# One stream of expert tiles across group borders, with the input transposed three tiles ahead

**Trace summary.** The page is one execution under the profiler, slowest core; times in us unless marked ns, Lnnn a source line. Parts: engine busy times, 40 slices in busy tenths (PEclk is TensorE's granted clock), DMA queues, the critical chain, the costliest instruction groups (busy, mean ns, idle before and its releaser), DMA issues.

```text
span 1137.3 us, 28208 instructions
## 1 busy us (share of the span) xinstructions
PE 812.4 (71%) x10145; PEld 680.0 (60%) x10145; DVE 732.3 (64%) x1310; ACT 734.9 (65%) x1554; POOL 466.6 (41%) x429
## 2 busy tenths in 40 slices
PE   3433189697876778788786888778786887887743
PEld 2221177676665666667675677667675675766641
DVE  5665067587857277577766767677765777675625
ACT  3434078686866577775776867776766786877520
POOL 5016520304751264521674083351763274441155
PEclk9999989898988678788898987989896988898955
DMA  7415526677585647859395867749493957758674
GB/s 251 151 31 124 103 53 137 115 142 125 155 141 116 102 88 141 147 126 126 101 181 122 135 122 140 123 125 123 116 171 91 156 104 142 132 131 124 133 97 97
DMA packets 300712, 143.32 MB, mean 126 GB/s; under 512 B 151651, under 2 KB 278307, under 8 KB 300067
## 3 DMA queue, kind: packets, MB, share of 16 engines
q1 hardware_dynamic: 273699, 80.68, 44.2%
q0 software_dynamic: 12544, 31.48, 10.7%
q10 hardware_dynamic: 14336, 29.37, 9.2%
HBM read 65.28 MB, written 57.28 MB: 108 GB/s over the span
## 4 chain that ended last, share of the span: by engine, by line
ACT 21%; PE 19%; DVE 15%; issue 12%; POOL 11%; DMA 11%; SPq 7%; ACTq 2%; DVEq 1%; POOLq 0%
PE ps_h L668 6%; DVE xy L1506 6%; POOL got L1327 4%; ACT hid L1102 4%; PE ps_f L683 4%; DMA k_rows<-states 3%; PE ps_a L758 2%; DVE xy L1686 2%; POOL sqx L1274 2%; POOL rows_in L1311 2%; POOL xn L1327 2%; SPq L527 2%; ACT sqx L1013 2%; ACT L1102 2%; DMA sqy<-sqx 2%
## 5 line engine op out<-in xcount | busy, mean ns | idle before, releaser
L1274 POOL TENSOR_TENSOR sqx<-sqx,sqy 128x512 f32<-128x512 f32 x64 | 98.0, 1557 | 463.3 <-ACT sqy L1014 365.4
L668 PE MATMUL ps_h<-turned,w_up 128*128 128x128 f32 x1248 | 208.0, 318 | 87.2 <-ACT turned L1095 70.5
L668 PEld LDWEIGHTS ps_h<-turned,w_up 128*128 128x128 f32 x1248 | 180.6, 222 | 122.8 <-ACT turned L1095 92.5
L1102 ACT ACTIVATE hid<-ps_h,w_up 128x128 f32<-128x128 f32 x624 | 180.2, 379 | 80.2 <-PE ps_h L668 52.7
L683 PE MATMUL ps_f<-w_res,hid 128*128 x1248 | 191.8, 303 | 5.5 <-ACT turned L1095 3.3
L683 PEld LDWEIGHTS ps_f<-w_res,hid 128*128 128x128 f32 x1248 | 175.8, 217 | 12.8 <-issue 10.8
L1327 POOL DMA_INDIRECT got<-rows_out,row_of x104 | 118.1, 1135 | 98.7 <-DMA rows_out<-turned 64.2
L1311 POOL DMA_INDIRECT rows_in<-xn,row_of x128 | 132.7, 1036 | 38.6 <-issue 38.3
L758 PE MATMUL ps_a<-k_rows,q_rows 128*32 128x16 f32 x4096 | 101.2, 247 | 43.1 <-DMA k_rows<-states 39.3
L758 PEld LDWEIGHTS ps_a<-k_rows,q_rows 128*32 128x32 f32 x4096 | 98.5, 209 | 45.8 <-DMA k_rows<-states 40.8
L1755 DVE COPY w_up<-w_res 128x516 f32 x156 | 82.7, 547 | 55.8 <-ACT hid L1102 32.3
(11 more groups left out here) (250 smaller groups left out, 1527.1 us busy)
## 6 DMA issues: line engine op xcount, KB each, us to landing
states<-xy ACTq DMA_DIRECT2D x32, 512.0 KB
k_rows<-states SPq DMA_DIRECT2D x128, 128.0 KB
x_tile<-rows_in SPq DMA_DIRECT2D x156, 64.0 KB, 2.8
rows_out<-turned SPq DMA_DIRECT2D x156, 64.0 KB
q_rows<-states SPq DMA_DIRECT2D x128, 64.0 KB
sqy<-sqx POOLq DMA_DIRECT2D x16, 448.0 KB, 4.3
sqy<-sqx POOLq DMA_DIRECT2D x16, 384.0 KB, 3.2
rows_in<-v_rows SPq DMA_DIRECT2D x2, 2496.0 KB, 10.2
```

The source lines that it names most:

```text
L668: last = nc.tensor.matmul(ps_h[:, c, :], w_up[:, n % WS, c * P:(c + 1) * P], turned[:, x_turn(n) % FS, 0, :], start=True, stop=True)
L1102: act.activation(hid[:, n % 2, c, :], ps_h[:, c, :], ACT.Gelu, bias=w_up[:, n % WS, HID + c:HID + c + 1]).then_inc(hidden_ready.sem, 1)
L1274: pool.tensor_tensor(out_, a, b, op).then_inc(sig.sem, 1)
```

**Old kernel.**

| what | value |
|---|---|
| time, median of 3 runs | 1137.66 us (1126.71 to 1140.32) |
| the profiled execution's own time | 1139.05 us |
| its span | 1137.3 us |
| TensorE (PE) busy | 812.4 us, 71% of the span |
| ScalarE (ACT) busy | 734.9 us, 65% |
| VectorE (DVE) busy | 732.3 us, 64% |
| GpSimd (POOL) busy | 466.6 us, 41% |
| mean granted TensorE clock | 0.87 of full speed |
| chain that ended last, by engine | ACT 21%, PE 19%, DVE 15%, issue 12%, POOL 11%, DMA 11%, SP queue 7% |

**Reference program.**

```python
def _L0_ffn_ref(x, Wg, W1, b1, W2, b2):
    x_flat = x.reshape(-1, Cc)
    scores = x_flat @ Wg
    topk_scores, topk_idx = jax.lax.top_k(scores, K)          # K = 2 of E = 8
    topk_w = jax.nn.softmax(topk_scores, axis=-1)
    cw = (jax.nn.one_hot(topk_idx, E, dtype=x.dtype) * topk_w[..., None]).sum(axis=1)
    y = jnp.zeros_like(x_flat)
    for e in range(E):
        h = jax.nn.gelu(x_flat @ W1[e] + b1[e], approximate=False)   # 128 -> 512
        out_e = h @ W2[e] + b2[e]                                     # 512 -> 128
        y = y + cw[:, e:e + 1] * out_e
    return y.reshape(Bb, Tt, Cc)
...
xn = _layernorm(x, axis=-1)
x = x + _L0_attn_ref(xn, ...) + _L0_ffn_ref(xn, ...)
```

**Change tried.** The 156 tiles become one stream: the transpose of a tile is issued three tiles ahead (`XA = 3`) in place of two, across the groups' borders, and the pipeline is filled once, at tile 0. Loads run eight tiles ahead over the borders too, except where the slot comes free in or before the step that scatters the tile's group; those are loaded at the start of the step after. The first step has nine tiles in place of ten, and the later steps share one more.

```diff
+XA = 3
-FIRST_TILES = 10
+FIRST_TILES = 9
...
-    step_tiles = {0: [None] * (10 - FIRST_TILES)}
+    step_tiles = {}
...
         def x_turn(n):
-            return n // TILES * (TILES + 2) + n % TILES
+            return n
+
+        def loaded_late(m):
+            g = m // TILES
+            scatter_step = -1 if g == 0 else g * GROUP - 2
+            if m < XT:
+                return 0
+            return scatter_step + 1 if tile_step[m - XT] <= scatter_step else None

         def y_turn(n):
-            return x_turn(n) + 2
+            return x_turn(n) + XA
...
-            def open_group(k, at):
-                for n in step_tiles.get(k, [])[at:at + 1]:
-                    if n % TILES == 0:
-                        for m in range(XT):
-                            load_rows(n + m)
+            def load_deferred(k):
+                for m in range(NTILES):
+                    if loaded_late(m) == k:
+                        load_rows(m)

             def tile_rows(k, at):
                 for n in step_tiles.get(k, [])[at:at + 1]:
-                    s = n % TILES
                     store_tile(n)
-                    if s + XT < TILES:
+                    if n + XT < NTILES and loaded_late(n + XT) is None:
                         load_rows(n + XT)
-                open_group(k, at + 1)
...
-                open_group(k, 0)
+                load_deferred(k)
...
-            def open_group(k, at):
-                for n in step_tiles.get(k, [])[at:at + 1]:
-                    if n % TILES == 0:
-                        tile_turn(n, turn_psum)
-                        tile_turn(n + 1, turn_psum)
+            def open_tiles(k):
+                for n in step_tiles.get(k, [])[0:1]:
+                    if n == 0:
+                        for m in range(XA):
+                            tile_turn(m, turn_psum)
                         tile_up(n)

             def first_layers(k, at):
                 for n in step_tiles.get(k, [])[at:at + 1]:
-                    if n % TILES + 1 < TILES:
+                    if n + 1 < NTILES:
                         tile_up(n + 1)

             def second_layers(k, at):
                 for n in step_tiles.get(k, [])[at:at + 1]:
-                    if n % TILES + 2 < TILES:
-                        tile_turn(n + 2, x_turned)
+                    if n + XA < NTILES:
+                        tile_turn(n + XA, x_turned)
                     tile_down(n)
-                open_group(k, at + 1)
...
             def copy_turn(e, parts):
                 act.wait_ge(turn_psum.sem, turn_psum.value(e))
                 if e >= FS:
-                    g, s = (e - FS) // (TILES + 2), (e - FS) % (TILES + 2)
-                    if s < TILES:
-                        act.wait_ge(hidden_psum.sem, hidden_psum.value(g * TILES + s))
-                    if s >= 2:
-                        act.wait_ge(y_stored.of(g * TILES + s - 2), y_stored.value(g * TILES + s - 2))
+                    n = e - FS
+                    act.wait_ge(hidden_psum.sem, hidden_psum.value(n))
+                    if n >= XA:
+                        act.wait_ge(y_stored.of(n - XA), y_stored.value(n - XA))
...
             def turned_rows(k, at):
                 for n in step_tiles.get(k, [])[at:at + 1]:
-                    copy_turn(y_turn(n), slice(0 if n % TILES + 2 < TILES else 1, 2))
-                open_group(k, at + 1)
+                    copy_turn(y_turn(n), slice(0 if n + XA < NTILES else 1, 2))
```

More of the change, by code:

```diff
@@ L846, in _ @@
                 o, n, j, far, routed = k - 1, k + 1, ln_block(k), k + 2, routed_group(k)
-                open_group(k, 0)
+                open_tiles(k)
                 if k == -1:
@@ L1103, in gelu, with open_tiles @@
                                    bias=w_up[:, n % WS, HID + c:HID + c + 1]).then_inc(hidden_ready.sem, 1)
[L1105 to L1110, removed]
+            def open_tiles(k):
+                for n in step_tiles.get(k, [])[0:1]:
+                    if n == 0:
+                        for m in range(XA):
+                            copy_turn(x_turn(m), slice(0, 1))
                         gelu(n)
```

**Outcome.** The edit hardly moved the run time (-0.45%).

The changed kernel took 1124.88 us (median of 20 runs, 1121.20 to 1132.98) against 1130.90 us before (20 runs, 1121.81 to 1140.32): a ratio of 0.9955, with a 95% interval of 0.9934 to 0.9976. That is about 6 us less at the medians; 29 had been forecast. Comparisons of the two traces overstate the gain by some 10 us.

A forecast was written before the change was run, and what follows sets the result against it. No engine alone was taken to bound the kernel; expert tiles run in lockstep between TensorE and ScalarE. From 1137.7 us, 16 for the lookahead and 13 for the borders were subtracted, giving 1108 us, range 1075 to 1134.

The forecast's parts named there:

- the larger of its two gains: Before each first layer: transposing three tiles ahead removes TensorE's wait for ScalarE's copy, about 16 us of 70.5 us.
- The third: First layer: about 68 us of its 208.0 us busy time lies on the chain, making 70.5 us of waits worth 23.
- The borders: Three group borders: row loads stand on the chain with 13.4 us in all; the single stream removes nearly all.
- the hazard: In-order queue: border loads hold other transfers 7.2 us at each of three borders, about 1160 us; slower given 0.07.
- The tile moved out of the first step: First step: one tile fewer moves 3 to 4 us of work into later steps and is worth nothing.

**Why the prediction was wrong: the larger of its two gains does not exist.**

**The main cause.** The forecast was 1108 us, about 29 us less; 16 of these were to come from transposing the input three tiles ahead. That gain is nil. With the lookahead alone, the groups kept apart, the kernel took 1134.4 us against 1131.4 us, a ratio of 1.0026 (0.9995 to 1.0057). On the single stream the third tile costs about 6 us at the medians: with two tiles ahead the kernel took 1118.6 us, with three 1124.9 us.

**The step that failed: the wait was priced by the releaser that the profile names.** Before the change TensorE waited 70.5 us, 61 times, ahead of the first layer, for ScalarE's copy of the transposed input. The prediction took a third of that as lying on the path and most of it as removable, and said that GELU and the second layer overlap. The third was the share of the first layer's own busy time on the chain, which says nothing of its waits: in the chain before the change all of ScalarE's copies together have 13.2 us, and its GELU 47.6. And the first layer waits for more than the copy: for VectorE's copy of the expert's weights, and for the GELU of the tile before, which must have emptied its only PSUM bank. ScalarE's timeline before the change shows how close copy and GELU lie:

```profile
388.62 1.15 ACT L1102 ACTIVATE hid<-ps_h,w_up 128x128 f32<-128x128 f32 x4 [0.45 <-PE ps_h L668]
389.78 0.38 ACT L1095 ACTIVATE turned<-ps_f 128x256 f32<-128x256 f32 x1
```

The copy is the next instruction behind the GELU and takes 0.4 us, so it came last and got the whole wait. In 49 of the 61 cases it starts within 0.1 us of the GELU's end, and only 23.9 of the 70.5 us lie behind that end (worked out from the timelines of the two engines). Even what went was not on the path: with the lookahead alone all idle time before the first layer fell from 87.2 to 76.7 us, 62.5 of it now named for GELU, and the time did not fall. In the changed kernel the wait for GELU is 69.8 us, 54 times. The kernel orders the GELU and the next first layer because the one reads the bank that the other overwrites. The Trainium skill's page "PSUM — Partial Sum Buffer", section "PSUM bank collisions raise a hardware error", says that two engines may not access one bank on the same quadrant of partitions at once; no run here shows what happens without that order.

**Nor is the GELU's bank what holds the kernel.** With a second bank for every other tile of a step's later places the wait for GELU fell from 69.8 to 27.9 us, and the kernel took 1121.9 us against 1124.9, with intervals that overlap. TensorE then waited 24.1 us for the next copy before a transpose, where it had waited 0.9. What the waits have in common is ScalarE's program, in which the tiles stand in line with the attention. After the change, for instance:

```profile
467.71 1.71 ACT L1075 ACTIVATE expo<-u,gain 128x256 f32<-128x256 f32 x4 [1.08 <-DVE u L1506]
...
469.43 1.28 ACT L1104 ACT_TABLE_LOAD   x1
...
470.73 1.14 ACT L1104 ACTIVATE hid<-ps_h,w_up 128x128 f32<-128x128 f32 x4
...
471.75 0.40 ACT L1097 ACTIVATE turned<-ps_f 128x256 f32<-128x256 f32 x1
...
472.02 1.13 PE L673 MATMUL ps_h<-turned,w_up 128*128 128x128 f32 x8 [1.72 <-ACT hid L1104]
```

The first layer of the last line was held not by the length of GELU but by the exponentials, which themselves waited 1.08 us for VectorE, and the table load ahead of it. The load is 1283 ns in this trace, 45 times ahead of GELU. The Trainium skill's page "ScalarE: Activation LUTs", section "What ACT_TABLE_LOAD costs", gives the same 1283 ns, and about 1380 ns more for a drain; here the load follows the exponentials and the GELU follows the load within 0.02 us, so the switch costs the load alone. That ScalarE's order sets the pace of the ordinary steps is what the moved waits point to; it was not tested by taking work out of ScalarE.

**The borders: the mechanism was right at two of three, and the net size was not reached with three tiles ahead.** 13 us were to come from the three borders, whose rows would be fetched as slots come free. TensorE's waits for rows there, 13.2, 5.3 and 5.7 us before the change, were none, none and 12.0 us after it. With two tiles ahead the single stream took 1118.6 us against 1131.4 us, a ratio of 0.9894 (0.9848 to 0.9939), so about 13 us in all. That this is the forecast's figure is partly luck, as the net has other terms than the prediction's. In the changed kernel the step with the first border is 19 us shorter. For 13.2 of them TensorE had waited there for a tile's rows, whose loads stood behind most of the states' loads in SyncE's queue (trace before the change):

```profile
366.92 0.43 SPq L527 DMA_DIRECT2D k_rows<-states  x1
367.40 0.45 SPq L490 DMA_DIRECT2D rows_out<-turned  x1
367.94 3.69 SPq L486 DMA_DIRECT2D x_tile<-rows_in  x8
```

The next step is 12 us longer. ScalarE reaches its weighing of gathered rows before they are there and waits 15.9 us; with that weighing put later in this one step the wait was 2.2 us and the kernel took 1120.5 us (0.9897; 0.9867 to 0.9927). So a part of what one step gained was given back where ScalarE next meets another chain, and the prediction did not ask what stands there. What else holds that step is open: with the weighing moved it was 4.9 us shorter, not 12.

**What the lookahead costs at the third border.** The rows of the last group can be loaded only when they are scattered; in the trace after the change the last scatter ends at 826.7 us. Three tiles ahead, TensorE's program has the transpose of that group's first tile at the first place of the step, ahead of a second layer and the attention's products, which could have run meanwhile. It waits there for 12.0 us, against 2.4 us with two tiles ahead. With this one transpose moved behind them, three tiles ahead took 1119.5 us, a ratio of 0.9888 (0.9855 to 0.9921), the level of two. So an early demand at one border accounts for the price of the third tile, within the noise of these runs. It also takes back what earlier steps gain: in the trace with ScalarE's weighing put later the wait at this place grew from 12.0 to 17.4 us. The prediction had the hazard on the wrong side: it feared that the early loads would block the queue, while it was the early use that blocked TensorE.

**The tile moved out of the first step** was called worth nothing. By the tile lists step 13 has eleven tiles after the change where it had ten, and the eleventh falls into the stretch from that step's copy of the mixed rows to the next one's. This stretch is 54.3 to 55.2 us long in the changed kernel and every variant of it, against 50.8 us before and 51.0 us with the lookahead alone, which keeps ten tiles in the first step. So a tile's work was paid near the end; no run changed the first step's tiles alone.

**The baseline.** The prediction counted from 1137.7 us, the median of three runs; the median of twenty is 1130.9 us. So the forecast time of 1108 us (its sum, 1137.7 - 16 - 13, gives 1108.7) lies 17 us under the measured one, but the gain, 6 us in place of 29, was missed by 23.

**What to carry to other kernels.**

A wait is put down to whatever came last, so before pricing its removal, list every semaphore that the instruction waits for and look for the second to last: where both come from one engine, one instruction apart, only that instruction's time is to be had (here 23.9 us of 70.5 at most, and none of it shortened the kernel). Work in an in-order program can be made ready too early as well as too late: moving a use ahead of its producer's earliest time stops all that stands behind it, so lookahead pays only where the data can be there and nothing else holds the same wait. And when a change frees a stretch, follow the engines to the next place where they meet another chain; a step that is 19 us shorter was worth 7 one step later.

**What the runs showed of the hardware.**

A store's issue is not its landing. In one trace each, with the first group's last store issued 10.0 us earlier, among the states' loads rather than behind a load of values, the gather that waits for it started only 5.9 us earlier: from issue to gather it took 8.5 us in place of 4.4. What held it in between, the loads in flight on the same queue or something else, was not measured.
